# Moving the opening chain, the list steps, the sends and the last combining in a two-layer expert kernel with attention

## The chip, the cores and the metric

One core of one Trainium2 chip. The metric is the device time of one execution in microseconds (us), as a median of runs. The engines: PE is TensorE (matrix products and transposes), DVE is VectorE, ACT is ScalarE, POOL is GpSimd, SP is SyncE, which here only issues DMAs. Every engine works through its own list of instructions in the order in which it was written; semaphores join the lists, and a wait holds all that stands behind it on the same engine.

## What is computed

Eight sequences of 512 tokens, 128 wide (4,096 tokens), float32: a mixture of experts, attention, and the same mixture again.

```python
def _L0_ffn_ref(x, Wr, br, W1, b1, W2, b2):
    scores = jnp.einsum('bsd,de->bse', x, Wr) + br
    _, topk_idx = jax.lax.top_k(scores, 2)          # 2 of 8 experts
    indicator = jax.nn.one_hot(topk_idx, 8, dtype=scores.dtype).sum(-2)
    weights = jax.nn.softmax(jnp.where(indicator > 0, scores, -jnp.inf), axis=-1)
    for i in range(8):
        h = jax.nn.relu(jnp.einsum('bsd,dh->bsh', x * indicator[..., i:i + 1], W1[i]) + b1[i])
        out = out + (jnp.einsum('bsh,hd->bsd', h, W2[i]) + b2[i]) * weights[..., i:i + 1]
x = x + 0.5 * _L0_ffn_ref(_layernorm(x), ...)
x = x + _L0_attn_ref(_layernorm(x), ...)            # 16 heads of 8
x = x + 0.5 * _L0_ffn_ref(_layernorm(x), ...)
```

## The kernel before

The tokens lie in `x`, 128 partitions by 32 columns of 128; sequence b is columns 4b to 4b+3. The work has four stages.

**Front.** x is loaded in four chunks of eight columns. DVE takes the statistics of a chunk (L1514 to L1520), POOL raises the variance to the power -1/2 (L712), DVE writes the normalized `xn` (L1531). PE turns four columns at a time (L1145), ACT copies, PE multiplies by the router's weights (L1150), ACT copies, PE turns back (L1156): eight such steps of four columns. DVE then picks two experts a token and gives each of the 8,192 (token, expert) pairs a place in 71 tiles of 128 pairs, a tile having one expert.

**First loop, 71 tiles.** For tile n POOL gathers 128 rows of xn (L725, eight buffers), PE turns them (`turn`, L1178), DVE copies (`turned`), PE multiplies by W1 (`up`, L1187), ACT and DVE each do half of the relu (`hidden`), PE multiplies by W2 (`down`, L1198), DVE adds the bias (`result`), SP stores the tile to `y_slots` (L859, four buffers). In iteration n PE runs turn(n+2), up(n+1), down(n), and DVE turned(n+2), hidden(n+1), result(n). Between the tiles the kernel slips in the **opening chain** of the attention for sequences 0 and 1: POOL gathers the finished rows (L557), they are combined with their weights into x (sequence 0 by DVE at tiles 25 and 26, sequence 1 by POOL, L566 to L573), the statistics (`take_in`, `moments`, DVE), the power (`deviation`, POOL, L579), the normalizing (sequence 0 by ACT, L957; sequence 1 by POOL, L586 and L589), the transpose (`turn_x`, L1256), the projections (L1261, L1265), their low parts (L1786, DVE), the stores of q and k (L795, SP) and their spread into `qx` and `kx` (L804, L805, SP). FIRST_TURN = 31 and FIRST_SCORE = 38 say at which tiles the transpose and the first of 32 score products (L1304), one a tile, stand.

**Attention**, eight sequences in a row, with the second mixture's routing of the sequence before between its matrix products: `norm2` (POOL), `top2` (DVE), `choose` and `places` (POOL), and `send`, eight indirect DMAs (L658) that put the normalized rows into `x_slots`, sorted by expert.

**Second loop, 71 tiles**, built like the first: SP loads a tile from `x_slots` (L831, seven buffers), PE turns it (L1207), up is L1216, down L1229, DVE's parts L1721, L1730, L1738, and POOL scatters the result (L769, one indirect DMA a tile). Before the scatter of tile m POOL also runs what stands at m: `places(6)` at 2, the eight sends of sequence 6 two at a time at 2 to 5, `norm2(7)` at 10, `choose(7)` at 24, `places(7)` at 28, the sends of sequence 7 two at a time at 29 to 32. The first 41 tiles hold only whole tiles of sequences 0 to 5; the rest is known when the **late list** (`tile_lists(1)`, L1624 to L1654, DVE) is there, at tile 30, and its rows are there when all is sent: SP waits for both ahead of load 41. DVE forms the last sums into x from rows that SP loads back: sequences 0 to 3, one of the two terms (four instructions, L1745) at each of the tiles 61 to 68; POOL does sequence 4 in four instructions (L669 to L677) at tiles 62, 64, 66 and 68; DVE does 5, 6 and 7 behind the last tile. Rows for 6 and 7 are loaded when every scatter has landed. SP stores each sequence when its sum is done.

`step` writes an instruction and a wait of DVE for its own result.

## Time and profile before

| | us |
|---|---|
| median of 3 runs | 862.96 (862.48 to 863.13) |
| the profiled execution, in all | 867.62 |
| its span, first to last instruction | 865.9 |
| PE busy in the span | 779.4 (90%) |
| DVE busy | 640.9 (74%) |
| ACT busy | 537.3 (62%) |
| POOL busy | 435.9 (50%) |
| mean granted clock of PE | 0.952 |

The difference between the profiled execution and its span lies outside the first and the last instruction. The granted clock is a share of full speed: 1.0 is 2.4 GHz, 0.5 is 1.2 GHz, and a value between is a mean over a stretch that has both. Since PE is the busiest engine, what shortens the kernel is a stretch in which PE waits or runs at the low level, or the ends, where it has little to do.

### The profile page before, as it was taken

To read this page: it belongs to the slowest core of one execution; us is meant where nothing else is said; L and a number is where in the kernel's file an instruction comes from. 1 tells how busy PE (TensorE), PEld (TensorE's weight loads), DVE (VectorE), ACT (ScalarE), POOL (GpSimd) and SP (SyncE) were. 2 spreads that over 40 slices of the span, in tenths; PEclk is the share of its full clock that TensorE was granted. 3 is DMA by queue.
4 is the path that set the end of the run, shared out by engine and by line. 5 is a ranking of instruction groups with operands and counts; after the bars stand their busy time and mean duration, and the time that the engine had idled before them with its cause. 6 is when DMAs were issued, how large, how long until landed. Compare 5 with 4: busy or idle time off the path is not lost. (4 is left out here: it accounts for less than half of the span.)

```text
span 865.9 us, 19664 instructions
## 1 busy us (share of the span) xinstructions
PE 779.4 (90%) x5042; PEld 539.7 (62%) x5042; DVE 640.9 (74%) x1900; ACT 537.3 (62%) x1161; POOL 435.9 (50%) x581
## 2 busy tenths in 40 slices
PE   3545998799999999999999999999999899979992
PEld 1214998699964555555555555555555379979982
DVE  6794555378778889788888898888878446666686
ACT  1374776456556766675766666767666667647750
POOL 4086565854346343573664754441513337775453
PEclk9855999899999999999999999999999899989997
DMA  8983232821246363272452642624531312222264
GB/s 329 287 204 89 77 82 59 225 71 44 55 129 192 78 200 85 82 225 82 139 168 78 193 115 81 204 83 139 146 96 61 91 34 81 83 77 79 82 220 137
DMA packets 104859, 107.89 MB, mean 125 GB/s; under 512 B 9890, under 2 KB 85026, under 8 KB 102658
## 3 DMA queue, kind: packets, MB, share of 16 engines
q1 hardware_dynamic: 96130, 88.59, 34.8%
q0 software_dynamic: 8640, 18.24, 7.5%
q8 instruction: 42, 0.69, 0.3%
q14 instruction: 47, 0.39, 0.1%
HBM read 42.29 MB, written 53.94 MB: 111 GB/s over the span
## 5 line engine op out<-in xcount | busy, mean ns | idle before, releaser
L1820 DVE TENSOR_REDUCE neg_max<-psum 128x1 f32<-128x512 f32 x512 | 331.4, 684 | 55.9 <-PE psum L1304 55.0
L1027 ACT ACTIVATE xn<-psum 128x512 f32<-128x512 f32 x512 | 276.1, 596 | 121.7 <-PE psum L1313 119.0
L1313 PE MATMUL psum<-qx,kx 128*128 128x512 f32 x512 | 228.0, 450 | 1.4 <-ACT xn L1027 0.9
L1304 PE MATMUL psum<-kx,qx 128*128 128x512 f32 x512 | 207.5, 405 | 8.0 <-DMA qx<-qx 5.2
L1313 PEld LDWEIGHTS psum<-qx,kx 128*128 128x128 f32 x512 | 96.1, 189 | 132.5 <-ACT xn L1027 109.9
L1325 PE MATMUL psum<-xn,vx 128*32 128x512 f32 x1024 | 137.9, 611 | 0.7 <-ACT xn L1027 0.7
L1304 PEld LDWEIGHTS psum<-kx,qx 128*128 128x128 f32 x512 | 96.9, 189 | 31.4 <-DVE neg_max L1820 12.1
L769 POOL DMA_INDIRECT y_rows<-ys,row_to x71 | 69.9, 985 | 55.8 <-DVE ys L1738 45.2
L725 POOL DMA_INDIRECT xs<-xn_rows,token x71 | 67.7, 954 | 38.2 <-PE psum L1178 19.1
L1198 PE MATMUL psum<-w_all,hT 128*128 x568 | 79.8, 285 | 0.8 <-issue 0.7
L1187 PE MATMUL psum<-xsT,w_up 128*128 128x128 f32 x568 | 78.6, 283 | 0.0
L949 ACT ACTIVATE hT<-psum,w_up 128x128 f32<-128x128 f32 x142 | 44.4, 363 | 53.8 <-PE psum L1187 53.5
L1229 PE MATMUL psum<-w_all,hT 128*128 x568 | 76.2, 278 | 1.2 <-DVE hT L1730 1.2
L1216 PE MATMUL psum<-xsT,xn 128*128 128x128 f32 x568 | 76.7, 278 | 0.6 <-ACT xn L968 0.6
L977 ACT ACTIVATE hT<-psum,xn 128x128 f32<-128x128 f32 x142 | 44.5, 364 | 51.3 <-PE psum L1216 49.0
L1198 PEld LDWEIGHTS psum<-w_all,hT 128*128 128x128 f32 x568 | 72.3, 198 | 5.0 <-issue 2.9
L658 POOL DMA_INDIRECT x_slots<-xr,dest x64 | 62.2, 972 | 24.3 <-issue 21.5
L557 POOL DMA_INDIRECT rows<-y_slots,slot_now x64 | 61.3, 958 | 23.8 <-issue 17.0
L1187 PEld LDWEIGHTS psum<-xsT,w_up 128*128 128x128 f32 x568 | 72.2, 199 | 0.8 <-issue 0.6
L1697 DVE TENSOR_SCALAR hT<-psum,w_up 128x128 f32<-128x128 f32 x142 | 43.3, 346 | 37.6 <-PE psum L1187 37.5
L1216 PEld LDWEIGHTS psum<-xsT,xn 128*128 128x128 f32 x568 | 70.0, 194 | 1.5 <-DVE xsT L1721 0.8
L1229 PEld LDWEIGHTS psum<-w_all,hT 128*128 128x128 f32 x568 | 69.9, 194 | 1.5 <-issue 1.5
(236 smaller groups left out, 955.5 us busy)
## 6 DMA issues: line engine op xcount, KB each, us to landing
x_slots<-unfilled SPq DMA_DIRECT2D x32, 576.0 KB, 3.5
qk_rows<-q_parts SPq DMA_DIRECT2D x16, 512.0 KB
qk_rows<-k_parts SPq DMA_DIRECT2D x16, 512.0 KB, 4.0
qx<-qk_rows SPq DMA_DIRECT2D x32, 256.0 KB
kx<-qk_rows SPq DMA_DIRECT2D x32, 256.0 KB
rows<-x_slots SPq DMA_DIRECT2D x71, 72.0 KB
w_all<-in_experts SPq DMA_DIRECT2D x8, 578.0 KB, 11.5
y_slots<-ys SPq DMA_DIRECT2D x71, 64.0 KB
```

Source lines behind the costliest of these rows:

```text
L658: nc.gpsimd.indirect_dma_start(x_slots, bass.IndirectOffsetOnAxis(ap=dest[:, j, t:t + 1], axis=0), xr[:, j, t, :], None).then_inc(sent, 16)
L725: nc.gpsimd.indirect_dma_start(xs[:, t % XS_DEEP, :], None, xn_rows, bass.IndirectOffsetOnAxis(ap=token[:, t:t + 1], axis=0)).then_inc(xs_ ...
L769: nc.gpsimd.indirect_dma_start(y_rows, bass.IndirectOffsetOnAxis(ap=row_to[:, m:m + 1], axis=0), ys2[:, m % DEEP, :], None).then_inc(y_out ...
L1027: nc.scalar.activation(probs[:, c % 2, j, :], ps_st[place], ACT.Exp, scale=HD ** -0.5).then_inc(exp_sb, 1)
L1187: mm = nc.tensor.matmul(ps_h[b][c], w_up[:, n % AHEAD, c * P:(c + 1) * P], xsT[:, b, :], start=True, stop=True)
L1198: mm = nc.tensor.matmul(ps_y[b], hT[:, b, c, :], w_all[:, one(e), W2_AT + c * D:W2_AT + (c + 1) * D].rearrange("p e n -> p (e n)"), start= ...
L1216: mm = nc.tensor.matmul(ps_h[b][c], w_up2[:, n % AHEAD, c * P:(c + 1) * P], xsT2[:, b, :], start=True, stop=True)
L1229: mm = nc.tensor.matmul(ps_y[b], hT2[:, b, c, :], w_all[:, one(e), W2_AT + c * D:W2_AT + (c + 1) * D].rearrange("p e n -> p (e n)"), start ...
L1304: nc.tensor.matmul(bank, qx[:, g, j, c * P:(c + 1) * P], kx[:, g, j, :], start=True, stop=True).then_inc(s_ps, 1)
L1313: nc.tensor.matmul(ps_st[place], kx[:, g, j, c * P:(c + 1) * P], qx[:, g, j, :], start=True, stop=True).then_inc(st_ps, 1)
L1325: mm = nc.tensor.matmul(ps_acc[32 * j:32 * j + 32, :], vx[:, c, J * g + j, :], probs[:, c % 2, j, :], start=(c == 0 and g % SHARE == 0), s ...
L1820: nc.vector.tensor_reduce(neg_max[:, g % 2, j, c:c + 1], bank, AX.X, ALU.max, negate=True).then_inc(s_max, 1)
```

## The change

Numbers of lines in the diff's text are of the changed file's functions; "tile" is the iteration n of a loop.

- Front: ACT normalizes the first 16 columns (BY_ACT = 4 groups of four) from `x`, with a shift that DVE computes; DVE takes all statistics and normalizes the last 16 columns.
- First loop: the opening chain of sequence 0 starts two tiles earlier (FIRST_TURN 29), its gather is issued in two blocks of four; the first score product is one tile later (FIRST_SCORE 39). `deviation(0)` stands at POOL's step 33 (from 31), the stores of q and k at SP's 31 (from 34), their spread at 33 (from 36). Sequence 1 is combined by DVE, one instruction a tile at tiles 42 to 49, and normalized by ACT at tile 61; its transpose is at tile 64 (from 60). POOL loses both.
- Second loop: POOL keeps only the power and the copy of the row numbers (`deviation2`, at its step 9), DVE forms the shift at tile 10, ACT normalizes the last sequence at tiles 11 and 13; transpose and routing are four tiles earlier; the late list is spread over tiles 27 to 34; `choose` is at 20, `places` at 24, and the sends one at a time at 25 to 32.
- End: DVE does all the last sums, three instructions a tile from tile 60, in order of the sequences.

```diff
-FIRST_TURN = 31
-FIRST_SCORE = 38
+FIRST_TURN = 29
+FIRST_SCORE = 39
+BY_ACT = 4
-FIRST_COMBINE = 61
+FIRST_COMBINE = 60
+EACH = 3
+LATE_STEPS = 8
@@ POOL
+            def deviation2(b):
+                pool.wait_ge(var2_ready, b + 1)
+                nc.gpsimd.tensor_tensor(rstd2[:], var_eps2[:], neg_half[:, 0:BT], ALU.pow).then_inc(rstd2_ready, 1)
+                pool.wait_ge(sent, 16 * TOPK * BT * b)
+                nc.gpsimd.tensor_copy(xr[:, :, :, D:D + 1].rearrange("p j t o -> p j (t o)"),
+                                      ids[:, :, BT * b:BT * b + BT]).then_inc(xr_ready, 1)
@@ POOL, first loop
-                if 25 <= t < 29:
-                    gather(0, (2 * t - 50, 2 * t - 49), 8 + E - 1)
-                if t == 31:
+                if 25 <= t < 27:
+                    gather(0, range(4 * t - 100, 4 * t - 96), 8 + E - 1)
+                if t == 33:
                     deviation(0)
-                if t == 48:
-                    combine(1)
-                if t == 60:
-                    norm(1)
+                if t == 62:
+                    deviation(1)
@@ POOL, second loop
-                if m == 10:
-                    norm2(NB - 1)
+                if m == 9:
+                    deviation2(NB - 1)
+                if m == 20:
+                    choose(NB - 1)
                 if m == 24:
-                    choose(NB - 1)
-                if m == 28:
                     places(NB - 1)
-                if 29 <= m < 33:
-                    send(NB - 1, (2 * m - 58, 2 * m - 57))
-                if m in (62, 64, 66, 68):
-                    combine_last(BY_POOL, m // 2 - 31)
+                if m == 25:
+                    pool.wait_ge(xr_first, NB)
+                    pool.wait_ge(xr_ready, 2 * NB)
+                if 25 <= m < 33:
+                    send(NB - 1, (m - 25,))
@@ SP, first loop
-                    if t == 34:
+                    if t == 31:
                         store_qk(0, 0)
                         store_qk(0, 1)
-                    if t == 36:
+                    if t == 33:
                         for g in range(G - 1):
                             expand_qk(0, g)
@@ ACT
+                def normalize(q):
+                    act.wait_ge(shifted_ready, q * 4 // CT + 1)
+                    for t in range(4 * q, 4 * q + 4):
+                        last = nc.scalar.activation(xn[:, t, :], x[:, t, :], ACT.Identity, bias=shift[:, t:t + 1], scale=rstd[:, t:t + 1])
+                    last.then_inc(xn_ready, 1)
+            def normalize_last(j):
+                if j == 0:
+                    act.wait_ge(shifted_ready, BY_ACT * 4 // CT + 3)
+                    act.wait_ge(sent, 16 * TOPK * BT * (NB - 1))
+                for t in range(BT):
+                    last = nc.scalar.activation(xr[:, j, t, 0:D], x[:, BT * (NB - 1) + t, :], ACT.Identity,
+                                                bias=shift2[:, t:t + 1], scale=rstd2[:, t:t + 1])
+                last.then_inc(xr_ready if j else xr_first, 1)
@@ DVE, first loop
+                if i == 3:
+                    dve.wait_ge(rows_in, 16 * TOPK * BT * 2)
+                if 3 <= i < 3 + TOPK * BT:
+                    combine_first(1, (i - 3) // BT, [(i - 3) % BT])
+                elif i == 20:
+                    shifted_means(1)
@@ DVE, second loop
+                elif n == 10:
+                    dve.wait_ge(rstd2_ready, NB)
+                    nc.vector.scalar_tensor_tensor(shift2[:], meanvar2[:, :, 0], -1.0, rstd2[:], ALU.mult, ALU.mult).then_inc(shifted_ready, 1)
-                elif n == 30:
-                    tile_lists(1)
+                elif 27 <= n < 27 + LATE_STEPS:
+                    late_lists(n - 27)
-                if FIRST_COMBINE <= n < FIRST_COMBINE + TOPK * len(BY_DVE):
-                    combine_last(BY_DVE[(n - FIRST_COMBINE) // TOPK], (n - FIRST_COMBINE) % TOPK)
-            for b in LAST:
-                for j in range(TOPK):
-                    combine_last(b, j)
+                if n >= FIRST_COMBINE:
+                    for i in range(EACH):
+                        combine_last(EACH * (n - FIRST_COMBINE) + i)
+            for i in range(EACH * (NT - FIRST_COMBINE), TOPK * TT):
+                combine_last(i)
```

**First loop, POOL, from the gather of the rows of sequence 0** (`rows`) on, before: L725 is the gather of one tile for the loop, L579 the power that waits for the variance.

```order
L557 DMA rows<-y_slots,slot_now 128x128 [waits slot_copied]
L557 DMA rows<-y_slots,slot_now 128x128
L725 DMA xs<-xn_rows,token 128x128 [waits xsT_ps]
...
L557 DMA rows<-y_slots,slot_now 128x128 x2
L725 DMA xs<-xn_rows,token 128x128 [waits xsT_ps] x3
L579 TENSOR_TENSOR rstd<-var_eps,neg_half 128x4 [waits var_ready]
L725 DMA xs<-xn_rows,token 128x128 [waits xsT_ps] x6
```

The same place in the change; L566 is L557, L588 is L579.

```order
L566 DMA rows<-y_slots,slot_now 128x128 [waits slot_copied]
L566 DMA rows<-y_slots,slot_now 128x128 x3
L725 DMA xs<-xn_rows,token 128x128 [waits xsT_ps]
L566 DMA rows<-y_slots,slot_now 128x128 x4
L725 DMA xs<-xn_rows,token 128x128 [waits xsT_ps] x7
L588 TENSOR_TENSOR rstd<-var_eps,neg_half 128x4 [waits var_ready]
L725 DMA xs<-xn_rows,token 128x128 [waits xsT_ps] x4
```

The power now has tiles 32 and 33 of the loop ahead of it as well.

**Second loop, POOL, behind the last of sequence 6's sends** (`x_slots<-xr,dest`), before: four scatters and the fifth of tile 9, then the norm of sequence 7.

```order
L658 DMA x_slots<-xr,dest 32896x144
L769 DMA y_rows<-ys,row_to 17408x128 [waits y_sb] x5
L607 TENSOR_TENSOR rstd<-var_eps,neg_half 128x4 [waits var2_ready]
L611 TENSOR_TENSOR xr<-x,meanvar 128x4x128 [waits rstd2_ready,sent,nT_ps]
L615 TENSOR_TENSOR xr<-xr,rstd 128x4x128 [waits xr_centered]
L617 TENSOR_TENSOR xr<-xr,rstd 128x4x128 [waits xr_first]
L618 COPY xr<-ids 128x8
L769 DMA y_rows<-ys,row_to 17408x128 [waits y_sb] x14
```

In the change:

```order
L667 DMA x_slots<-xr,dest 32896x144
L770 DMA y_rows<-ys,row_to 17408x128 [waits y_sb] x4
L674 TENSOR_TENSOR rstd<-var_eps,neg_half 128x4 [waits var2_ready]
L676 COPY xr<-ids 128x8 [waits sent]
L770 DMA y_rows<-ys,row_to 17408x128 [waits y_sb] x11
```

The power is one scatter earlier and the three wide operations are gone from POOL.

**Second loop, DVE, tiles 9 and 10 of the change**: L1775 is `turned2`, L1784 `hidden2`, L1792 `result2`, L2023 the new shift.

```order
L1792 TENSOR_TENSOR ys<-psum,xn 128x128 [waits y_out2,y_ps]
L2023 SCALAR_TENSOR_TENSOR shift<-meanvar,rstd 128x4 [waits rstd2_ready]
L1775 COPY xsT<-psum 128x128 [waits h_ps,xsT_ps]
L1784 TENSOR_SCALAR hT<-psum,xn 128x128 [waits y_ps,w_up_sb,h_ps]
L1784 TENSOR_SCALAR hT<-psum,xn 128x128
L1789 TENSOR_TENSOR row_to<-rows,unused_no 128x1
L1792 TENSOR_TENSOR ys<-psum,xn 128x128 [waits y_out3,y_ps]
```

Before, nothing stood between those two tiles on DVE; now a wait for POOL's power does, ahead of tile 12's copy.

## Rows read from the trace of the kernel before

**Rows 1.** Busy time by stretch: each engine (instructions), granted clock, DMA share, GB/s.

```profile
242.00:697.00 455.00, 447.46 (x2413) 237.12 (x2411) 372.09 (x829) 307.95 (x607) 210.05 (x299) 0.99 0.44 127
...
761.00:774.00 13.00, 7.67 (x51) 7.46 (x50) 9.15 (x34) 3.90 (x9) 9.38 (x12) 0.74 0.20 61
774.00:829.00 55.00, 55.00 (x494) 54.91 (x493) 34.42 (x150) 39.46 (x88) 30.77 (x33) 1.00 0.35 110
```

**Rows 2.** Timeline, PE, first loop: start, duration, line, output from input, [idle before, releaser].

```profile
136.31 0.27 PE L1178 MATMUL psum<-ident,xs 128*128 128x128 f32 x1
...
140.64 0.33 PE L1178 MATMUL psum<-ident,xs 128*128 128x128 f32 x1 [2.27 <-DMA xs<-xn_rows,token]
...
144.22 0.71 PE L1256 MATMUL psum<-ident,xb 128*128 128x128 f32 x4
144.78 0.27 PE L1178 MATMUL psum<-ident,xs 128*128 128x128 f32 x1
```

**Rows 3.** Timeline, POOL, first loop: the power of sequence 0.

```profile
136.69 1.04 POOL L579 TENSOR_TENSOR rstd<-var_eps,neg_half 128x4 f32<-128x4 f32 x1 [6.64 <-DVE var_eps L1765]
```

**Rows 4.** Timeline, PE, first loop, around the first score product (L1304).

```profile
162.90 0.27 PE L1178 MATMUL psum<-ident,xs 128*128 128x128 f32 x1
...
169.26 0.77 PE L1304 MATMUL psum<-kx,qx 128*128 128x512 f32 x1 [5.20 <-DMA qx<-qx]
...
177.82 0.27 PE L1178 MATMUL psum<-ident,xs 128*128 128x128 f32 x1
```

**Rows 5.** Timeline, DMA issues of SP, first loop: q and k out, and in again.

```profile
154.17 0.89 SPq L795 DMA_DIRECT2D qk_rows<-q_parts  x2
...
163.52 0.33 SPq L804 DMA_DIRECT2D qx<-qk_rows  x1
...
167.67 0.59 SPq L805 DMA_DIRECT2D qx<-qx  x1
```

**Rows 6.** Timeline, front: DVE's last 16 columns, PE's fourth step, and ACT's norm.

```profile
20.72 4.19 DVE L1531 TENSOR_SCALAR xn<-x,meanvar,rstd 128x128 f32<-128x128 f32 x16
...
20.78 1.01 PE L1145 MATMUL psum<-ident,xn 128*128 128x128 f32 x4
...
138.23 1.65 ACT L957 ACTIVATE xb<-x,shifted_mean,rstd 128x128 f32<-128x128 f32 x4
```

**Rows 7.** Timeline, second loop, tiles 8 to 11: PE and POOL.

```profile
723.04 0.27 PE L1207 MATMUL psum<-ident,rows 128*128 128x128 f32 x1
...
727.52 0.96 POOL L769 DMA_INDIRECT y_rows<-ys,row_to  x1 [0.30 <-DVE ys L1738]
...
729.78 1.05 POOL L607 TENSOR_TENSOR rstd<-var_eps,neg_half 128x4 f32<-128x4 f32 x1
```

**Rows 8.** Timeline, second loop, around the late list: PE, and one step of DVE.

```profile
761.01 0.27 PE L1207 MATMUL psum<-ident,rows 128*128 128x128 f32 x1
...
763.38 0.91 DVE L1644 TENSOR_TENSOR beyond<-tile_no,seg_ends 128x720 f32<-128x720 f32 x1
...
768.40 0.45 PE L1207 MATMUL psum<-ident,rows 128*128 128x128 f32 x1 [5.33 <-DVE xsT L1721]
...
774.23 0.27 PE L1207 MATMUL psum<-ident,rows 128*128 128x128 f32 x1
```

**Rows 9.** Timeline, second loop: the last send (POOL), then load 41 (SP).

```profile
776.92 0.97 POOL L658 DMA_INDIRECT x_slots<-xr,dest  x1 [0.31 <-issue]
...
781.00 0.34 SPq L831 DMA_DIRECT2D rows<-x_slots  x1
```

**Rows 10.** Timeline, end of the second loop: PE, DVE and POOL.

```profile
829.43 0.27 PE L1207 MATMUL psum<-ident,rows 128*128 128x128 f32 x1
...
833.54 1.13 DVE L1745 SCALAR_TENSOR_TENSOR x<-qx,weight,x 128x128 f32<-128x128 f32 x4
...
842.16 1.94 DVE L1735 TENSOR_TENSOR row_to<-rows,unused_no 128x1 int32<-128x1 f32 x1
...
852.78 1.09 POOL L769 DMA_INDIRECT y_rows<-ys,row_to  x1 [0.46 <-DVE ys L1738]
```

More of the change, by code:

```diff
@@ L909, in _ @@
             load_tiles()
-            for i, b in enumerate(BY_DVE):
-                sp.wait_ge(combined, i + 1)
-                store_out(b)
-            sp.wait_ge(seq_combined, NB + 1)
-            store_out(BY_POOL)
-            scattered(NT)
-            load_results(6)
-            load_results(7)
-            for i, b in enumerate(LAST):
-                sp.wait_ge(combined, len(BY_DVE) + i + 1)
+            for b in range(NB):
+                if b == EARLY_BATCHES - 2:
+                    scattered(NT)
+                    load_results(EARLY_BATCHES)
+                    load_results(EARLY_BATCHES + 1)
+                sp.wait_ge(combined, b + 1)
                 store_out(b)
@@ L1629, in tile_lists @@
                 ends2 = seg_ends[:, 0:segs]
-                if late:
+                if "jumps" in parts:
+                    step(nc.vector.tensor_tensor_scan(ends2, ones_s[:, 0:segs], lens[:, 0:segs], 0.0, ALU.mult, ALU.add))
+                    step(nc.vector.tensor_tensor(jump[:, 0:segs], starts[:, 1:segs + 1], starts[:, 0:segs], ALU.subtract))
+                    step(nc.vector.tensor_tensor(jump[:, 0:segs], jump[:, 0:segs], lens[:, 0:segs], ALU.subtract))
+                if "beyond" in parts:
+                    step(nc.vector.tensor_tensor(beyond[:, 0:hi - lo, 0:segs], tile_no[:, lo:hi].unsqueeze(2).to_broadcast(span),
+                                                 ends2.unsqueeze(1).to_broadcast(span), ALU.is_ge))
@@ new lines, in list_steps @@
+                if "seg" in parts:
+                    step(nc.vector.tensor_reduce(seg[:, lo:hi], beyond[:, 0:hi - lo, 0:segs], AX.X, ALU.add))
+                if "weigh" in parts:
+                    step(nc.vector.tensor_tensor(beyond[:, 0:hi - lo, 0:segs], beyond[:, 0:hi - lo, 0:segs],
+                                                 jump[:, 0:segs].unsqueeze(1).to_broadcast(span), ALU.mult))
+                if "sum" in parts:
+                    step(nc.vector.tensor_reduce(tile_f[:, lo:hi], beyond[:, 0:hi - lo, 0:segs], AX.X, ALU.add))
@@ new lines, in list_steps @@
+                if "rows" in parts:
+                    step(nc.vector.tensor_copy(seg_i[:, lo:hi], seg[:, lo:hi]))
+                    nc.vector.tensor_scalar(expert2[:, lo:hi], seg_i[:, lo:hi], E - 1, None, ALU.bitwise_and)
+                    step(nc.vector.tensor_tensor(tile_f[:, lo:hi], tile_f[:, lo:hi], tile_no[:, lo:hi], ALU.add))
+                    step(nc.vector.tensor_scalar(tile_f[:, lo:hi], tile_f[:, lo:hi], float(E * REGION // P), None, ALU.min))
+                    nc.vector.tensor_scalar(first_row[:, lo:hi], tile_f[:, lo:hi], float(P), None, ALU.mult).then_inc(lists, 1)
@@ new lines, in early_lists @@
+            def early_lists():
+                dve.wait_ge(rank_sb, EARLY_BATCHES)
+                nc.vector.tensor_copy(counts_i[:, 0, :], rank[:, BT, :]).then_inc(lists_sb, 1)
+                dve.wait_ge(lists_sb, 1)
+                step(nc.vector.tensor_scalar(full_i[:], counts_i[:, 0, :], P.bit_length() - 1, None, ALU.logical_shift_right))
+                step(nc.vector.tensor_copy(lens[:, 0:E], full_i[:]))
+                list_steps(0, ("jumps", "beyond", "seg", "weigh", "sum", "rows"))
@@ L1638, in tile_lists @@
                 else:
[L1639 to L1654 removed]
+                    list_steps(1, (("jumps",), ("beyond",), ("seg",), ("weigh",), ("sum",), ("rows",))[k - 2])
             def slot_map():
@@ L1738, in result2, with combine_last @@
                 nc.vector.tensor_tensor(ys2[:, n % DEEP, :], ps_y[n % 2], w_up2[:, n % AHEAD, B2_AT:B2_AT + D], ALU.add).then_inc(y_sb, 1)
-            def combine_last(b, j):
-                if j == 0:
+            def combine_last(i):
+                b, j, t = i // (TOPK * BT), i // BT % TOPK, i % BT
+                at = BT * b + t
+                if j == 0 and t == 0:
                     dve.wait_ge(last_rows_in[b % EARLY_BATCHES], 16 * (b // EARLY_BATCHES + 1))
-                for t in range(BT * b, BT * b + BT):
-                    last = nc.vector.scalar_tensor_tensor(x[:, t, :], last_rows[:, b, j, t % BT, :], weight[:, j, t:t + 1],
-                                                          x[:, t, :], ALU.mult, ALU.add)
-                if j == 0:
-                    step(last)
-                else:
-                    last.then_inc(combined, 1)
+                last = nc.vector.scalar_tensor_tensor(x[:, at, :], last_rows[:, b, j, t, :], weight[:, j, at:at + 1],
+                                                      x[:, at, :], ALU.mult, ALU.add)
+                if t == BT - 1:
+                    if j == 0:
+                        step(last)
+                    else:
+                        last.then_inc(combined, 1)
             def take_in(b, j):
```

157 lines of the change are left out of this document (76 added, 81 removed).

## The prediction

> **What bounds the kernel now.** I read first the busy time by stretch. In the attention, 455 us, PE is busy for 447.46 at a clock of 0.99, and from 774 to 829 for the whole 55 [rows 1]. The change touches nothing inside the attention, and where PE has no gap, work taken from another engine shortens nothing. So what can be won lies in the gaps of PE, and I read the list of PE's waits and then the timeline around each. There are four. In the first loop PE waits 2.27 us for the gathered rows of tile 32 [rows 2], because POOL's power stands ahead of that gather and waits for DVE's variance [rows 3]; and 5.20 us at the first score product for q and k [rows 4]. In the second loop it waits 5.33 us for DVE, which works through the late list in one piece [rows 8], and the end runs below PE's pace: from tile 62's turn at 829.43 to the last scatter at 852.78 [rows 10].
>
> A wait costs more than its length: PE comes back at the low level. From 761 to 774 the granted clock is 0.74 [rows 1], and the transpose of 0.27 us takes 0.45 right behind the wait [rows 8]. So I price a wait from turn to turn, as the interval less what the tiles in it take. One tile takes (829.43 - 774.23) / 29 = 1.90 us [rows 8, 10]; with a score product I take 2.16 (one product adds 0.26, and the later tiles of that stretch have that pitch).
>
> **First loop, wait for tile 32.** 136.31 to 144.78 is 8.47 for two tiles and the transposes for sequence 0, which take 0.56 (144.22 to 144.78) [rows 2]: 8.47 - 3.80 - 0.56 = 4.1 lost. In the change the variance comes two tiles earlier and the power stands two gathers later, about 7.6 us of room against a gather that was late by 2.3. The gather of sequence 0 must be in by tile 23 instead of 25: its last DMA is issued about 2.5 us earlier (one block less between), the need is 3.8 earlier, and some 3.5 us of room were there, by the pitch of the tiles; I count no wait, 1 at the worst. **-4.1** (-4.1 to -2.5).
>
> **First loop, first score product.** 162.90 to 177.82 is 14.92 for three tiles: less 3 x 2.16, 8.4 lost [rows 4]. The two stores of q and two of k take from 154.17 to 163.52, 9.35 us, then the nine issues of the spread keep SP until 168.26 [rows 5]. In the change the chain is two tiles earlier and the product one later, 5.9 us in all, and q's stores start some 3 us ahead of k's, since SP already stands at them at tile 31. Together 9 us against 5.2: the wait goes. What is late next: SP stands from its step 33 until the spread is issued and stores no tile meanwhile. `y_slots` has four buffers, so DVE's result(37) needs the store of tile 33, which lands, by my count, 13 us behind k's low part, the need being 14 us behind it. **-8.4**, and **+0.5** for the store (0 to +4.8: the stores as slow as before).
>
> **Sequence 1 by DVE and ACT.** Eight combining instructions of 1.13 / 4 = 0.28 us [rows 10], one a tile; PE's tile is 2.16 there, DVE's about 1.6, so 1.9 still fits. ACT's norm is 1.65 us [rows 6] in a tile where it has 0.7 free; PE uses ACT's half of the relu one tile later, which covers the other 1.0. POOL's loss of both is worth nothing, it waits there. **+0.2** (0 to +0.6). Were the cover gone, each 0.28 would be paid, 2.2 us.
>
> **Front.** DVE would end xn at 21.0 instead of 24.91, because two chunks' norms, 3.9 us, leave it (half the 4.19 us is one chunk) [rows 6]. But PE is not fed by the last columns: it starts step 4 at 20.78 with the clock just rising, and all after is its own pace. ACT needs 1.65 us for four columns [rows 6] where DVE needs 1.05, and must also copy for PE: my count puts step 4 at 21.3. **+0.7** (-1 if the clock rises sooner, +2.2 if one more step runs at the low level).
>
> **Second loop, tile 10.** This is the step that the change adds. DVE waits there for POOL's power. POOL is behind: it must issue sequence 6's eight sends between its scatters, each DMA 0.96 + 0.30 us, and stands at the scatter of tile 8 at 727.52 [rows 7]. The power follows at 728.5, takes 1.05, and DVE goes on at 729.7. The copy of tile 12 stands behind the wait, and PE's turn of tile 13, at 723.04 before [rows 7], waits for that copy: until 730.1, 7.1 us. ACT and POOL have nothing to lose. Behind the wait the low level costs what it does behind the list: 768.40 to 774.23 is 5.83 for two tiles, 2.0 over [rows 8]. **+9.1** (+8 to +10.5).
>
> **Second loop, late list.** 761.01 to 774.23 is 13.22 for three tiles: 7.5 lost [rows 8]. Cut in eight, its longest piece is 0.91 us [rows 8]; DVE is busy 34.42 / 29 = 1.19 us a tile [rows 1], overlaps counted twice, so a tile of 1.90 nearly holds both. **-7.4** (-7.5 to -6).
>
> **Sends.** Before, the last send is at 776.92 and load 41 at 781.00, 4.1 later [rows 9]; eleven DMAs at 1.275 separate it from the end of `places`, so that was at 762.9, 5.7 us behind the start of tile 28 (761.01 - 3.8). In the change tile 24 starts at 761.01 - 11.4 + 9.1 = 758.7; `places` ends about 5 us later, POOL being less behind, and fifteen DMAs follow (scatters between the sends): last send 782.8, load 41 at 786.9, landed at 789.2 if it takes 2.3 (2 to 2.9; gather 32 took 2.9 from the power's end [rows 2, 3]). PE wants it at 774.23 + 11.4 + 9.1 - 7.4 = 787.3. **+2.5**: 1.9 of wait and 0.6 of low level (0 to +4).
>
> **The end.** From 829.43 PE needs six tiles (11.4) and five half tiles of 0.9, and result and issue follow within about 1.2: 846.5 against 852.78 [rows 10], 6.3 lost. DVE had four combining instructions a tile, and POOL's wide ones stretched DVE's tiny `row_to`, elsewhere 0.15, to 1.94 [rows 10]. Now there are three, and nothing wide on POOL. The fifteen left of sequences 4 and 5, 4.2 us, hide under the last scatter and the reload; the tail behind stays. **-6.0** (-6.3 to -4).
>
> A rule that speaks against this piece: the Trainium skill, page "SBUF — State Buffer", section "Who interferes with whom", says that DVE and GpSimd share a port pair as an exclusive lock, and the same page's box on GpSimd's DMAs that their descriptors are not written while an operation of DVE holds it. If each scatter waited for three combining instructions, POOL's pitch would be 2.1 against 1.90, 11 x 0.2 = 2 us more at the end. The trace has 1.09 for a scatter beside DVE's combining against 0.96 elsewhere [rows 7, 10], which leaves the pitch under 1.90; I go by that.
>
> **The sum.** -4.1 - 8.4 + 0.5 + 0.2 + 0.7 + 9.1 - 7.4 + 2.5 - 6.0 = -12.9. Against the profiled execution, 867.62, that gives 854.7. That execution is 4.7 above the median of the runs, 862.96; the terms are waits that the other runs have too, so I take them off the median: **850.1**.
>
> **Rivals.**
> 1. POOL is at its power in time, so DVE does not wait at tile 10. For it: POOL's waits for `y_sb` behind tile 5 are short. Against: all its idle pieces there are issue time. It gives 850.1 - 9.1 = 841.0. Chance 0.10.
> 2. The first loop's wait only moves: SP's block starves the four buffers. The stores as slow as before put tile 33's store 4.8 us late, and 3.2 of low level follow (8.4 - 5.2): 850.1 + 7.5 = 857.6. Chance 0.14.
> 3. Slower than before: the clock. Behind the new 7.1 us wait PE may stay at 1.2 GHz for longer than the one tile of [rows 8]. A tile at that level costs 1.88 more, so it decides from the seventh such tile; until tile 22 it would be eleven, 20.7 us: 870.8. Against it: the tile behind the 5.33 us wait is back at full pace by 774.23. Chance 0.05.
> 4. DVE becomes the bound where it is given more: the pieces of the list and the combining each cost what they last beyond PE's room, half of both gains goes, +6.7: 856.8. Chance 0.05.
> 5. Each scatter at the end waits for the three combining instructions, 11 x 0.2 = 2 more: 852.1. The 1.09 speaks against it. Chance 0.04. (It is what the lock of the Trainium skill's page "SBUF — State Buffer" would do to the scatters.)
>
> **How the numbers follow.** The forecast has 0.62. About 0.2%, 1.7 us, is what a measurement of this kernel tells from no change. All but rival 3 are below 861.2, but their terms can add up, and rival 2 with the upper ends of front, sends and tile 10 reaches it: faster 0.90, same 0.04, slower 0.06. The forecast's bounds alone give about 845 to 856; the range takes in rivals 2, 4 and 5, 843.5 to 858.5, and leaves out 1 and 3, with 0.15 and a little of the rest.
>
> **What would show it.** No wait of PE over 1 us from tile 25 to 40 of the first loop; in the second a wait of 7 us at the turn of tile 13 whose releaser is DVE's copy, with DVE's idle time ended by POOL's power; no wait at tiles 27 to 34; one of some 2 us at the turn of tile 41; eleven tiles of 1.9 at the end. Wrong if the wait at tile 13 is absent or over 10 us, if DVE's result(37) waits for a store, or if PE's step 4 in the front starts behind 23 us.

## The result, and the profile after

| | median, us | runs |
|---|---|---|
| kernel before | 862.72 (861.96 to 863.13) | 4 |
| changed kernel | 852.74 (852.45 to 853.60) | 4 |
| predicted | 850.1 (843.5 to 858.5) | |

The ratio is 0.9887, 95% interval 0.987 to 0.9904: 10.0 us faster where 12.9 was forecast. One term, the store, is off by 4.3, which is more than the sum is off, and the errors cancel in part.

The two profiled executions on record are 15.0 us apart (span 865.9 and 850.9). 4.2 of these are no part of the change's worth, as the first experiment shows, so below the changed kernel is set against that experiment's trace of the kernel before (span 862.3), called "the second trace of before". The two are 11.4 us apart, and I locate the difference by the starts of PE's turns: L1178 and L1207 before, L1201 and L1230 after. "Turn 41" is the turn of tile 41.

| place | forecast | second trace of before against after |
|---|---|---|
| front, up to turn 3 of the first loop | +0.7 | -0.7 (-0.2 in a second trace of after) |
| tile 32, turns 3 to 39 | -4.1 | -4.2 |
| score product and store, turns 39 to 44 | -8.4 + 0.5 | -3.6 |
| sequence 1, up to turn 70 | +0.2 | -0.3 |
| attention and the start of the second loop | 0 | +1.0 |
| tile 10, turns 12 to 21 | +9.1 | +9.5 |
| late list, turns 21 to 35 | -7.4 | -7.8 |
| sends, turns 35 to 41 | +2.5 | +0.6 |
| end, turn 41 to the last scatter | -6.0 | -6.1 |

From the last scatter to the end of the span +0.3 is left. But for rounding the rows add up to the 11.4 of this pair of traces, where the medians are 10.0 apart. Two traces of one kernel differ by up to 0.5 in a row, and by 4.3 in the attention, so a row is good to about half a microsecond; the late list is -7.4 against the first trace of before.

The row of the attention has several things in it. Behind turn 70 of the first loop the changed kernel has one score product more, since FIRST_SCORE is one later, and PE idles 0.35 behind it: 0.8 are lost by the end of the loop. In the middle PE waits 0.88 for POOL's `xr` at 386.94, and 1.1 are lost; the trace of experiment 6 has no such wait. At the end of the attention 1.0 is won (experiments 3 and 4), and 0.3 are lost at turn 3 of the second loop.

**The wait for tile 32.** Timeline, PE, changed kernel: the turns of tiles 31 and 32 (answers to [rows 2]). No wait stands there, and what the second interval has over 1.90 is the projection.

```profile
136.19 0.27 PE L1201 MATMUL psum<-ident,xs 128*128 128x128 f32 x1
...
138.99 0.27 PE L1201 MATMUL psum<-ident,xs 128*128 128x128 f32 x1
```

**Where a new wait took the place of the old one, first loop.** Timeline of the DMA issues of SP, changed kernel (start, duration, line, output from input; it answers to [rows 5]).

```profile
142.13 0.89 SPq L796 DMA_DIRECT2D qk_rows<-q_parts  x2
145.04 0.91 SPq L796 DMA_DIRECT2D qk_rows<-k_parts  x2
145.99 2.75 SPq L859 DMA_DIRECT2D y_slots<-ys  x2
150.17 0.33 SPq L805 DMA_DIRECT2D qx<-qk_rows  x1
...
154.86 0.59 SPq L806 DMA_DIRECT2D qx<-qx  x1
155.49 19.46 SPq L859 DMA_DIRECT2D y_slots<-ys  x10
```

The same stretch on DVE and PE of the changed kernel; the second fence answers to [rows 4].

```profile
157.59 0.61 DVE L1743 TENSOR_SCALAR hT<-psum,w_up 128x128 f32<-128x128 f32 x2 [0.52 <-PE psum L1210]
162.99 0.29 DVE L1751 TENSOR_TENSOR ys<-psum,w_up 128x128 f32<-128x128 f32 x1 [4.78 <-DMA y_slots<-ys]
```

```profile
158.29 0.27 PE L1201 MATMUL psum<-ident,xs 128*128 128x128 f32 x1
...
163.62 0.45 PE L1201 MATMUL psum<-ident,xs 128*128 128x128 f32 x1 [3.28 <-DVE xsT L1734]
...
167.26 0.27 PE L1201 MATMUL psum<-ident,xs 128*128 128x128 f32 x1
```

The wait of 5.20 for `qx` is gone. But SP issues tile 33's store only at 155.49, behind the nine issues of the spread, and DVE's `result(37)` waits 4.78 for that store to land. `turned(39)` and so on stand behind it on DVE: PE waits 3.28, and the tile after that takes 3.64 where its neighbours take 2.13.

**The wait that the change adds, second loop.** Timeline of POOL, DVE and PE of the changed kernel around tile 10 (answers to [rows 7]), and PE's clock there by stretch (columns as in [rows 1]).

```profile
715.52 0.97 POOL L770 DMA_INDIRECT y_rows<-ys,row_to  x1 [0.30 <-issue]
716.52 1.05 POOL L674 TENSOR_TENSOR rstd<-var_eps,neg_half 128x4 f32<-128x4 f32 x1
```

```profile
706.23 0.17 DVE L1836 TENSOR_SCALAR var_eps<-meanvar 128x4 f32<-128x4 f32 x1
...
717.60 0.16 DVE L2023 SCALAR_TENSOR_TENSOR shift<-meanvar,rstd 128x4 f32<-128x4 f32 x1 [7.93 <-POOL rstd L674]
```

```profile
718.12 0.45 PE L1230 MATMUL psum<-ident,rows 128*128 128x128 f32 x1 [6.88 <-DVE xsT L1775]
...
721.89 0.42 PE L1230 MATMUL psum<-ident,rows 128*128 128x128 f32 x1
...
724.32 0.27 PE L1230 MATMUL psum<-ident,rows 128*128 128x128 f32 x1
```

```profile
712.00:718.00 6.00, 0.00 (x0) 0.00 (x0) 0.40 (x3) 0.20 (x1) 4.88 (x7) 0.85 0.17 54
718.00:722.00 4.00, 3.88 (x18) 3.87 (x19) 1.62 (x8) 3.44 (x8) 1.91 (x2) 0.50 0.17 51
722.00:725.00 3.00, 3.00 (x25) 3.00 (x24) 1.66 (x7) 1.37 (x5) 0.96 (x1) 0.83 0.19 52
```

The variance is there at 706.4; POOL comes to the power ten microseconds later. PE stands 6.88, comes back at 1.2 GHz (granted 0.50 from 718 to 722) and is back at full speed with the third tile.

**The list and the end.** Timeline of the changed kernel: PE's turns 32 and 33 (answer to [rows 8]); the last send on POOL and load 41 on SP (answer to [rows 9]); two turns near the end and the last scatter (answer to [rows 10]).

```profile
758.58 0.27 PE L1230 MATMUL psum<-ident,rows 128*128 128x128 f32 x1
...
760.48 0.27 PE L1230 MATMUL psum<-ident,rows 128*128 128x128 f32 x1
```

```profile
771.30 0.97 POOL L667 DMA_INDIRECT x_slots<-xr,dest  x1 [0.30 <-issue]
```

```profile
774.37 0.34 SPq L832 DMA_DIRECT2D rows<-x_slots  x1
```

```profile
829.80 0.27 PE L1230 MATMUL psum<-ident,rows 128*128 128x128 f32 x1
...
831.81 0.27 PE L1230 MATMUL psum<-ident,rows 128*128 128x128 f32 x1
```

```profile
837.52 1.04 POOL L770 DMA_INDIRECT y_rows<-ys,row_to  x1 [0.30 <-DVE ys L1792]
```

The interval up to turn 33 is 1.90 instead of 7.39. Load 41 is issued 3.1 behind the start of the last send and lands 1.8 later; PE's turn 41 comes 0.3 late for it. The last scatter stands at 837.5.

### The profile page after: what moved, and what is told of

It is laid out like the page before. It is cut to its first block, busy times and chain, and to the rows that moved or that the text cites. A ratio compares the mean times of both kernels' runs of the same rounds, so it can differ in the third digit from the quotient of the medians.

```text
span 850.9 us, 19675 instructions
## 1 busy us (share of the span) xinstructions
PE 770.1 (91%) x5042; PEld 534.3 (63%) x5042; DVE 634.7 (75%) x1904; ACT 546.3 (64%) x1189; POOL 420.9 (49%) x568
## 4 chain that ended last, share of the span: by engine, by line
PE 75%; DVE 8%; POOL 5%; issue 5%; DMA 4%; ACT 2%; SPq 1%; DVEq 0%; POOLq 0%; ACTq 0%
PE psum L1336 14%; PE psum L1348 13%; PE psum L1327 12%; PE psum L1210 7%; PE psum L1221 7%; PE psum L1239 6%; PE psum L1252 6%; PE psum L1284 1%; POOL x_slots L667 1%; DVE neg_max L1876 1%; PE psum L1173 1%; POOL y_rows L770 1%; PE psum L1201 1%; POOL rows L566 1%; DMA y_slots<-ys 1%
## 5 line engine op out<-in xcount | busy, mean ns | idle before, releaser
L1327 PEld LDWEIGHTS psum<-kx,qx 128*128 128x128 f32 x512 | 96.8, 189 | 25.5 <-DVE neg_max L1876 11.7
L725 POOL DMA_INDIRECT xs<-xn_rows,token x71 | 67.8, 955 | 43.0 <-PE psum L1201 25.9
L1221 PE MATMUL psum<-w_all,hT 128*128 x568 | 76.8, 278 | 0.9 <-issue 0.9
L1252 PE MATMUL psum<-w_all,hT 128*128 x568 | 76.5, 278 | 0.1
L566 POOL DMA_INDIRECT rows<-y_slots,slot_now x64 | 61.2, 957 | 23.8 <-issue 17.3
L1221 PEld LDWEIGHTS psum<-w_all,hT 128*128 128x128 f32 x568 | 69.8, 192 | 4.6 <-issue 2.7
L1252 PEld LDWEIGHTS psum<-w_all,hT 128*128 128x128 f32 x568 | 70.0, 194 | 0.3 <-issue 0.2
## 6 DMA issues: line engine op xcount, KB each, us to landing
w_all<-in_experts SPq DMA_DIRECT2D x8, 578.0 KB, 11.4
```

The source lines that it names most:

```text
L566: nc.gpsimd.indirect_dma_start(rows[:, t, j, :], None, y_slots if known is None else y_slots[0:known * P], bass.IndirectOffsetOnAxis(ap=sl ...
L1221: mm = nc.tensor.matmul(ps_y[b], hT[:, b, c, :], w_all[:, one(e), W2_AT + c * D:W2_AT + (c + 1) * D].rearrange("p e n -> p (e n)"), start= ...
L1252: mm = nc.tensor.matmul(ps_y[b], hT2[:, b, c, :], w_all[:, one(e), W2_AT + c * D:W2_AT + (c + 1) * D].rearrange("p e n -> p (e n)"), start ...
L1327: nc.tensor.matmul(bank, qx[:, g, j, c * P:(c + 1) * P], kx[:, g, j, :], start=True, stop=True).then_inc(s_ps, 1)
```

## The experiments

The median of the kernel before differs a little from one set of runs to the next (862.6 to 863.7), so each kernel is compared by its ratio to the kernel before of its own set. That of the changed kernel is 0.9887 and, run again, 0.988; the mean, 0.9884, is "the changed kernel" below, and a ratio's difference of 0.001 is 0.86 us. An interval is about 0.0015 to either side, so differences of about 2 us and less are decided by traces, where they are decided.

**1. The kernel before, again.** No edit.

> The kernel before, unchanged, to see how executions of it differ. The traces of the two kernels are 15.0 us apart (865.9 against 850.9), the medians 10.0. Some 4 us of the difference lie in the last 15 us of the attention: before, PE waits 1.73 for DVE there and the granted clock is 0.65 for the following 9 us. Theory: that clock belongs to this one execution, whose total of 867.62 is 4.7 above the median; then other executions have a span near 861 and a higher mean clock than 0.952, and a new profile shows the transpose of the last four xr blocks followed by a clock near 1. Rival: every execution of it has the low clock there; then all spans are near 861 with the same pattern and the surplus of the one profile lies elsewhere, or its new profile shows 865 again.

863.40 (10 runs), ratio 0.9996 (0.9985 to 1.0006). Every execution has the mean clock 0.956; the first profile had 0.952. End of the attention, PE's timeline in the first profile of before, and its busy time by stretch there (columns as in [rows 1]; the clock is the 0.65):

```profile
678.82 0.66 PE L1237 MATMUL psum<-ident,xr 128*128 128x128 f32 x4 [1.73 <-DVE attn L1849]
...
680.11 1.76 PE L1325 MATMUL psum<-xn,vx 128*32 128x512 f32 x8
```

```profile
678.80:684.00 5.20, 5.18 (x25) 3.15 (x25) 0.00 (x0) 2.66 (x5) 0.00 (x0) 0.65 0.18 45
```

and the same place in its second trace:

```profile
677.84 0.66 PE L1237 MATMUL psum<-ident,xr 128*128 128x128 f32 x4 [1.71 <-DVE attn L1849]
...
679.12 1.07 PE L1325 MATMUL psum<-xn,vx 128*32 128x512 f32 x8
```

The same wait of 1.7 us once has a low clock behind it and once not. Loop 2 starts 4.2 us earlier in the second trace (693.15 against 697.33), which is nearly all of the 4.7 by which the first profile was above its median. The theory holds.

**2. The changed kernel, again.** No edit.

> The changed kernel, unchanged, beside the others on one chip, as the measure for them. Theory: its ratio to the kernel before stays near 0.989, and its mean clock, like the last four executions (0.957 to 0.959), does not differ much between executions. Rival: executions differ by several us as the one profile of before did (867.62 against 862.96).

852.55 (852.23 to 853.86), ratio 0.988 (0.9864 to 0.9895); span 852.1. Between its two traces the turns differ by up to 1.3 us, of which 0.5 arise in the front and 0.6 at turns 41 and 42.

**3. The early list in its old order.** The change also turned round two steps of the list that is computed in the attention.

```diff
-                list_steps(0, ("jumps", "beyond", "seg", "weigh", "sum", "rows"))
+                list_steps(0, ("jumps", "beyond", "seg", "expert", "weigh", "sum", "rows"))
...
+                if "expert" in parts:
+                    step(nc.vector.tensor_copy(seg_i[:, lo:hi], seg[:, lo:hi]))
+                    nc.vector.tensor_scalar(expert2[:, lo:hi], seg_i[:, lo:hi], E - 1, None, ALU.bitwise_and)
```

and the same two lines no longer under `"rows"` for this list.

> The changed kernel, with the list of the first 41 tiles computed in the old order (the two instructions for the expert ahead of the product and its sum). Theory: in the old order DVE's wide product falls beside POOL's wide subtraction and takes 1.35 instead of 0.50 us, attn comes 1.0 later, PE waits 1.7 instead of 0.75, and that is the edge from which the clock can fall: +1.0 us where it does not fall, +4 where it does. Rival: the order makes no difference (within 0.3 us) and the last stretch of the attention differs between executions by chance.

854.61, ratio 0.9895 (0.9878 to 0.9911): 1.0 over the changed kernel, within the intervals. PE's timeline at the end of the attention, changed kernel and then this one:

```profile
669.80 0.66 PE L1260 MATMUL psum<-ident,xr 128*128 128x128 f32 x4 [0.75 <-DVE attn L1905]
...
671.09 1.06 PE L1348 MATMUL psum<-xn,vx 128*32 128x512 f32 x8
```

```profile
670.60 1.07 PE L1260 MATMUL psum<-ident,xr 128*128 128x128 f32 x4 [1.83 <-DVE attn L1909]
...
672.88 1.65 PE L1348 MATMUL psum<-xn,vx 128*32 128x512 f32 x8
```

PE waits 1.83 instead of 0.75, and what stands behind the wait takes 1.65 where it takes 1.06 at full clock. What was stretched on DVE is not the product (0.49 here) but the bit operation for the expert, which takes 0.19 in the changed kernel:

```profile
666.23 0.97 DVE L1666 TENSOR_SCALAR expert<-seg_i 128x41 int32<-128x41 int32 x1
```

One more instruction, for `first_row`, takes 0.94 here; the changed kernel has one such long one in place of two, `tile_f` at 0.91.

**4. The new order of the list alone,** on the kernel before (the two lines moved behind the sum; there the early and the late list are one function, so both have the new order).

> The kernel before with one piece of the change alone: in the lists, the two instructions for the expert behind the product and its sum. Theory: DVE's wide product in the early list, which takes 1.35 us beside POOL's wide subtraction, runs ahead of it in 0.50; attn comes 0.8 to 1.0 earlier, PE's wait at the end of the attention falls from 1.71 to about 0.8, and the clock does not fall behind it: -1 to -2 us, 861.6 to 862.6 if the kernel before is at 863.5. Rival: another of DVE's instructions is stretched in its place (as the early list in its old order shows, with 0.97 for the expert) and nothing is won: within 0.3 us.

862.38 (12 runs), ratio 0.9995 (0.9985 to 1.0005): no difference that can be measured. The interval, -1.3 to +0.4 us, holds the rival's answer and the theory's lowest. The mechanism of the theory is there all the same. DVE and POOL in the first profile of before (in its second trace the product takes 1.35 too):

```profile
674.47 1.35 DVE L1649 TENSOR_TENSOR beyond<-beyond,jump 128x328 f32<-128x328 f32 x1
```

```profile
674.39 1.07 POOL L611 TENSOR_TENSOR xr<-x,meanvar 128x512 f32<-128x512 f32 x1 [0.53 <-DMA x_slots<-xr,dest]
```

DVE and PE in this kernel:

```profile
672.63 0.50 DVE L1647 TENSOR_TENSOR beyond<-beyond,jump 128x328 f32<-128x328 f32 x1
```

```profile
676.40 0.66 PE L1237 MATMUL psum<-ident,xr 128*128 128x128 f32 x4 [0.81 <-DVE attn L1849]
```

The rival is there in part: DVE's `tile_f` is stretched in this kernel, 0.91 instead of 0.19. The second loop starts 1.0 earlier than in the second trace of before, counted from turn 70 of the first. In this execution the clock then falls at the start of the second loop (0.50 from 694 to 696), and turns 2 to 4 come 1.4 later: won at 676 and lost at 694. Whether the other executions lost it in the same way is not shown.

**5. The power ahead of the last sends.**

```diff
+                if m == 5:
+                    deviation2(NB - 1)          # the power alone
                 if 2 <= m < 6:
                     send(NB - 2, (2 * m - 4, 2 * m - 3))
                 if m == 9:
-                    deviation2(NB - 1)
+                    own_numbers(NB - 1)         # wait for the sends, copy ids
```

> The changed kernel, with POOL's power for sequence 7 put at tile 5 of the second loop, ahead of the last two sends of sequence 6, and the copy of the numbers left at tile 9. Theory: DVE's wait of 7.9 us at tile 10 is the queue of eight sends and the scatters that POOL works off ahead of the power (power at 716.5, variance there at 706.4). Then the power ends near 709, DVE does not wait, and PE has neither the 6.9 us wait nor the slow tile behind it: -8.9 us, 843.8. Rival: what is late is DVE's own chain or the landing of the sends, on which ACT's norm waits: then the wait moves to PE's transpose at tile 14 and less than 5 us are won.

847.33 (846.00 to 848.12), ratio 0.9811 (0.9792 to 0.9831): 6.3 under the changed kernel. Neither quite as the theory nor as the rival has it. PE's wait at turn 13 and the slow tile behind it are gone (8.9 us by the turns), and 2.7 come back two tiles on, where ACT writes into `xr` and must wait for the sends out of it. Timeline, ACT and PE; the row of PE names no releaser ("issue"), and that it is ACT's part of the relu, which stands in ACT's list behind this norm, is read from the order of the lists:

```profile
713.88 1.65 ACT L1005 ACTIVATE xr<-x,shift,rstd 128x128 f32<-128x128 f32 x4 [2.83 <-DMA x_slots<-xr,dest]
```

```profile
716.26 1.13 PE L1244 MATMUL psum<-xsT,xn 128*128 128x128 f32 x8 [2.98 <-issue]
```

The last send starts at 711.51 and has landed 2.4 later. In the changed kernel DVE's long wait hid this. Half of the rival is right, then: the landing is what comes second.

**6. The spread in three parts.**

```diff
-                    if t == 33:
-                        for g in range(G - 1):
-                            expand_qk(0, g)
+                    if 33 <= t < 33 + G - 1:
+                        expand_qk(0, t - 33)
```

> The changed kernel, with the spread of q and k cut in three, one group of heads ahead of each of the stores of tiles 33, 34 and 35, instead of all three ahead of 33. Theory: DVE waits 4.8 us for the store of tile 33, since that store is issued behind nine DMAs of 1.5 MB, at 155.5, and lands at 163.0; with one group ahead of it it is issued near 152.3 and lands in time: -4.6 us, 848.1. Rival: the DMA engines are full from 150 to 160 anyway (share 1.0), the store is late wherever it stands, or the last group now comes late for its score product: within 1 us of the changed kernel.

848.03 (847.32 to 848.56), ratio 0.9821 (0.9805 to 0.9838): 5.4 less; by the turns 4.65 at turn 42. Tile 33's store is issued at 152.61 instead of 155.49. Timeline of this kernel, SP and PE:

```profile
152.61 0.38 SPq L858 DMA_DIRECT2D y_slots<-ys  x1
153.19 0.32 SPq L805 DMA_DIRECT2D qx<-qk_rows  x1
```

```profile
160.48 0.27 PE L1200 MATMUL psum<-ident,xs 128*128 128x128 f32 x1
...
161.40 0.48 PE L1326 MATMUL psum<-kx,qx 128*128 128x512 f32 x1
...
162.61 0.27 PE L1200 MATMUL psum<-ident,xs 128*128 128x128 f32 x1
```

No wait of PE is left there, the first score product's included. So the store was late by its place in SP's list and behind the transfers ahead of it, and the new wait cost what the theory says.

**7. The late list in one tile.**

```diff
-                elif 27 <= n < 27 + LATE_STEPS:
-                    late_lists(n - 27)
+                elif n == 30:
+                    for k in range(LATE_STEPS):
+                        late_lists(k)
```

> The changed kernel, with all eight steps of the late list in one tile, 30, as before. Theory: PE waits 5 us for DVE at the turn of tile 32 or 33 again and has a slow tile behind it: +7.4 us (860.1 if the changed kernel is at 852.7). Rival: since the sends end only at 771.3 and load 41 comes at 774.4, the time won by the steps is partly given back there, so in one piece it costs less: a part of the 7.4 us, down to +3, comes back because the sends, which follow POOL's own pace, are then ahead.

860.38 (9 runs, 858.03 to 862.05), ratio 0.997 (0.9956 to 0.9984): +7.4 over the changed kernel. PE waits 5.50 at the turn of tile 33, and the turns put the cost at 7.9, of which 0.5 comes back up to turn 41, half of it since PE does not wait for load 41 then. The rival's giving back is real and small.

```profile
765.02 0.45 PE L1230 MATMUL psum<-ident,rows 128*128 128x128 f32 x1 [5.50 <-DVE xsT L1775]
```

**8. Four of the last combining a tile.** FIRST_COMBINE = 61, EACH = 4; POOL still combines nothing.

> The changed kernel, with DVE's last combining at four instructions a tile from tile 61, as the kernel before had it, instead of three from tile 60; POOL still has none. It tells which half of the change at the end brought the 6 us. Theory: POOL's wide instructions were the greater part, since they stretched DVE's tiny row_to from 0.15 to 1.94: then four a tile cost at most 0.2 us a tile more than PE's 1.90, +1 to +2. Rival: DVE's four instructions a tile were it: +4 to +6.

854.38 (853.26 to 856.56), ratio 0.9909 (0.9889 to 0.993): +2.2, which the intervals do not quite part from no change, and +1.5 in the traces from turn 65 to the last scatter. The end brought 6.1, so by the traces POOL's four wide instructions were about three quarters of it. DVE and POOL in the second trace of before, then DVE in this kernel:

```profile
838.58 1.94 DVE L1735 TENSOR_TENSOR row_to<-rows,unused_no 128x1 int32<-128x1 f32 x1
```

```profile
839.21 1.28 POOL L673 TENSOR_TENSOR x<-x,xn 128x512 f32<-128x512 f32 x1
```

```profile
834.84 0.15 DVE L1789 TENSOR_TENSOR row_to<-rows,unused_no 128x1 int32<-128x1 f32 x1
```

None of the twelve `row_to` of the end takes over 0.16 here; in the second trace of before three of them, 0.66, 1.94 and 0.88, are together 3.0 longer. The rest of the 4.6 is not traced to an instruction.

**9. The front by DVE.** All 32 columns of the first normalizing by DVE, chunk by chunk; BY_ACT = 0.

> The changed kernel, with all 32 columns of the first normalizing by DVE, chunk by chunk as in the kernel before, and none by ACT. Theory: PE's fourth step starts at 20.8 either way and all behind it is PE's own pace, so the two differ by less than 0.5 us, and a part of 1 us between traces (turn 3 of the first loop at 82.47 in one execution of the changed kernel and 82.97 in another) is the moment at which the clock rises. Rival, the prediction's: ACT's norms cost 0.7, so this kernel is 0.7 faster; or they bring 0.6, as the first pair of traces has it.

854.11 (853.69 to 854.83), ratio 0.9895 (0.9878 to 0.9911): 1.0 slower, within the intervals. In the trace PE's fifth step starts at 22.85 here and at 22.63 and 22.21 in the two traces of the changed kernel. The forecast's +0.7 has the wrong sign; whether ACT brings anything is not settled.

**10. The power of sequence 0 back at tile 31.**

> The changed kernel, with POOL's power of sequence 0 put back ahead of the gather of tile 31, instead of 33. It tells which of the two moves took the wait for tile 32 away: the variance two tiles earlier, or the power two gathers later. Theory: the variance alone would do, with 1.5 us to spare; POOL waits some 2 to 3 us for it, PE not: within 0.5 us. Rival: the gathers behind it come late again and PE waits, +2 to +4.

852.97, ratio 0.9878 (0.9861 to 0.9894): no difference. POOL now waits 2.70 for the variance and PE does not. The variance two tiles earlier does it alone.

```profile
132.24 1.04 POOL L588 TENSOR_TENSOR rstd<-var_eps,neg_half 128x4 f32<-128x4 f32 x1 [2.70 <-DVE var_eps L1821]
```

**11. Experiments 5 and 6 together.**

> The changed kernel with the two single edits together: the spread in three parts, and the power at tile 5 ahead of the last two sends. Theory: the edits lie 500 us apart and add up, -4.6 and -6.2 in the traces: 10.8 under the changed kernel, 841.8, and 2 to 3 above the kernel that has its steps moved so that ACT does not wait for the landing of the sends (839.7). Rival: what the first loop gains is lost where PE comes ahead of something else in the attention, and less than 9 is left.

842.38 (841.55 to 844.20), ratio 0.9763 (0.9747 to 0.9779): 10.4 less. The sum of the two alone is 11.7 (6.3 + 5.4), so they add up within the intervals; by the turns they are 6.2 and 4.3 at the two places.

**12. Both, with the sends out of the way.** The spread as in 6, and:

```diff
-                if 2 <= m < 6:
-                    send(NB - 2, (2 * m - 4, 2 * m - 3))
-                if m == 9:
-                    deviation2(NB - 1)
+                if 2 <= m < 5:
+                    send(NB - 2, range(3 * m - 6, min(3 * m - 3, TOPK * BT)))
+                if m == 4:
+                    deviation2(NB - 1)
+                if m == 9:
+                    own_numbers(NB - 1)
...
-                if 25 <= m < 33:
-                    send(NB - 1, (m - 25,))
+                if 26 <= m < 30:
+                    send(NB - 1, (2 * m - 52, 2 * m - 51))
```

and each step from the shift (DVE) to the late list one tile later.

> The changed kernel with both of its new waits taken out: the spread in three parts as in stores_between, and POOL's power for sequence 7 right behind the eight sends of sequence 6, which go three, three and two to tiles 2, 3 and 4; the steps from DVE's shift at tile 10 up to the late list one tile later (ACT's norms at 12 and 14, since they wait for those sends to land), and the sends of sequence 7 two a tile from tile 26. Theory: -4.7 for the spread and -8.9 for tile 10, with nothing waiting at ACT: 13.6 less than the changed kernel, 839.1. Rivals: the sends land behind ACT's start again, and 3 of it are left as in the kernel with the power ahead of the sends (-10.9, 841.8); or a new wait stands at load 41 (one to 2 us).

**839.67 (836.99 to 840.39), ratio 0.9734 (0.9721 to 0.9747)**: 23 us under the kernel before, 13 under the changed one. POOL's power starts at 703.74, ACT's two norms at 706.41 and 710.46 wait for nothing, and no wait of PE over 1 us is left in the second loop from its start to turn 70. Turns 12 to 21 take 9.2 less than in the changed kernel, so the landing of the sends costs nothing here. PE's list of waits in the first loop still has the first gather:

```profile
PE psum L1205 <- DMA xs<-xn_rows,token: 8.2, 1, 8.2
```

## Why the prediction was near, and where its steps failed

- **Tile 32, -4.1: right** (-4.2). The reason given had two halves, and experiment 10 shows that the second, the power two gathers later, was not needed.
- **Score product, -8.4: right. The store, +0.5: this is the step that failed most.** The mechanism was named and its price put at "0 to +4.8"; it cost 4.65 (turn 42, experiment 6) to 4.8 (-8.4 + 4.8 = -3.6). I let tile 33's store land 13 us behind k's low part, which gave it under 3 us from its issue. The issue was where I had it, the landing took 7.4, behind 1.5 MB of spread with the DMA engines busy for 0.96 of the time from 150 to 160. The same rows show a transfer's price in that crowd: q's and k's stores needed five microseconds. It is rival 2 that came, at less than its 7.5 us: DVE waited the 4.8 in full, PE felt 3.28 of it, and the low clock behind it cost 1.5 (3.64 instead of 2.13) instead of the 3.2 taken. Two of the signs named beforehand speak of this step and went against the prediction: result(37) waits for a store, and PE has a wait over 1 us between tiles 25 and 40 (turn 41 stands in iteration 39).
- **Sequence 1, +0.2:** -0.3, nothing to see.
- **Front, +0.7: wrong sign, small.** PE's step 4 is at 20.75 and 20.33 in two traces, not 21.3.
- **The attention, 0: the sentence "The change touches nothing inside the attention" was wrong.** One score product moves behind turn 70, and the early list's steps are in another order: DVE's product no longer meets POOL's wide subtraction (0.50 instead of 1.35 us), and PE's wait at the end of the attention halves. The new order is worth 1 us in a trace and nothing measurable in the runs (experiments 3 and 4). The Trainium skill's page "SBUF — State Buffer", section "Who interferes with whom", has this rule: a DVE instruction with two inputs in SBUF contends with a GpSimd one that reads SBUF. The trace agrees: the product took 1.35 beside POOL's L611, and `row_to` 1.94 beside L673 at the end. I had used that section for the scatters only; it bore on what the change reorders and on what it takes off POOL.
- **Tile 10, +9.1: right** (+9.5), by the mechanism named. What I did not see is what comes second there: the landing of the sends, 2.7 us, hidden by the wait (experiment 5). Rival 1's price of 9.1 holds where the sends too are out in time, as in experiment 12 (9.2 in turns 12 to 21); where only the power is in time it is 6.2.
- **Late list, -7.4: right** (-7.8; +7.4 when undone). **End, -6.0: right** (-6.1), with POOL's wide instructions as the larger cause and DVE's four a tile as the smaller.
- **Sends, +2.5: too much** (0.3 of wait where 1.9 was expected, 0.6 in all). The last send was within a microsecond of the count. The landing was not: 4.1 + 2.3 taken from rows of before, 3.1 + 1.8 measured, so the load just made it.
- **Rival 5, each scatter held by the combining:** the scatters took 0.96 to 1.08 and the last turns 1.90 to 2.01 each. The pitch stays at PE's; that form of the rule did not show. **Rival 3** did not come: the low clock lasted one tile and a part of the next. **Rival 4** neither: the pieces of the list cost 0.1 to 0.2 in a few tiles.
- **Profile against median.** Taking the terms off the median was right in its reason: the profile of before had 4.2 us that one execution alone had. In the number it did not help: 867.62 less the sum, 854.7, is 2.0 from the 852.74 measured, and 850.1 is 2.6. The 854.7 would have been near by luck.

The sum came near in part by luck: the store was 4 too cheap, and the sends 2 and the front 1 too dear.

## What to carry to other kernels

When several DMAs are issued ahead of a store whose buffer is needed again, price its landing behind all their bytes, and put the store between them: with three of the nine ahead of it instead of all, 5 us were won. A wait that depends on an engine with a backlog should be costed by when that engine gets there, and a fix by what stands behind the wait next (here the landing of the sends). Take a second trace before explaining a difference at one place.

## What the hardware showed unasked

- The clock behind a short wait differs between executions of one kernel: with 1.71 and 1.73 us of wait at the same instruction it stayed at full speed once and was at 0.65 for several microseconds once, 4.2 us apart. Which of them comes is not settled.
- After a wait of 5 to 7 us the tile behind it repeats well: 3.77 at tile 10 (6.88 of wait, changed kernel), 3.78 behind the late list in one piece (5.50, experiment 7), against 1.90 at full clock.
- Of DVE's instructions beside POOL's wide ones, the two-input product was stretched (1.35 against 0.50), and so were small ones with one input (0.91 to 0.97 against 0.19, experiments 3 and 4); the sum over the product was not. Changed kernel, DVE and POOL, for that sum:

```profile
666.51 0.50 DVE L1668 TENSOR_REDUCE tile_f<-beyond 128x41 f32<-128x328 f32 x1
```

```profile
666.39 1.04 POOL L620 TENSOR_TENSOR xr<-x,meanvar 128x512 f32<-128x512 f32 x1 [0.70 <-DMA x_slots<-xr,dest]
```
